# A decoder layer with a hard-routed expert block: tokens sorted by expert on the chip, and the feed-forward of one half placed between the experts of two

## The chip, the cores and the metric

The kernel runs on one core of one Trainium2 chip. The metric is device microseconds from start to end; the median of three runs is shown, and one profiled execution of the same kernel. The engines are TensorE (PE, its weight loads PEld), VectorE (DVE), ScalarE (ACT), GpSimd (POOL) and SyncE (SP), which here only issues DMAs. Each has its own list of instructions, which it works through in order; semaphores tie the lists together.

## What is computed

x is 4 x 256 tokens of 256 values. One decoder layer, three residual steps, each on the layer norm of x:

```python
x = x + attention(layernorm(x))     # conv of 3 taps to q, k, v of 64; blocks of 16 tokens; 8 heads of 64
x = x + experts(layernorm(x), token_ids, ctx)
x = x + feed_forward(layernorm(x))  # ternary weights 1024 x 256, silu(up) * gate, down

def experts(h, token_ids, ctx):     # ctx: 4 experts of 256 x 256, used as gate, up and down weights
    expert_ids = min(clip(token_ids, 0, 12499) // 3125, 3)
    for e in range(4):
        y = (silu(h @ ctx[e].T) * (h @ ctx[e].T)) @ ctx[e].T
        out = where(expert_ids == e, y, out)
    return out
```

A token's expert follows from its token number alone. Up to the last step everything is computed in pairs of float16 numbers, a high and a low part, whose products are added in float32.

## The kernel before

The 1024 tokens are two halves of 512, each half 4 tiles of 128 tokens (`TILES`, `NT`). Blocks of 16 tokens are interleaved between two sets of 64 partitions, so that attention works within a tile.

**Attention** of a half goes: layer norm on VectorE (`stats_of`, `moments`, an inverse root on GpSimd, `normalise`), transposes on TensorE, high parts on ScalarE (`features`) and low parts on VectorE (`features_low`); a convolution for keys and values (`conv_kv`, 18 matmuls) and for queries (`conv_q`, 12); per head a product of two matmuls (`t_product`), whose high part ScalarE writes (`t_high`, line 505) and whose low part VectorE writes (`t_low`, line 801); 96 small score matmuls (`scores`, lines 1147 to 1149); a softmax on VectorE with the exponential on ScalarE; transposed probabilities, mixed values (line 1169), the heads' output (line 1182), the projection (line 1193) and its addition to x (line 912). The order on TensorE is written by hand: a few products of the second half's keys (`conv_kv(1, range(0, 3))`) stand before the first `t_product`, and the scores of the first half stand among the products of the second. `features_low(1)` stands on VectorE behind the writing of a causal table (lines 791 and 792).

**Experts.** For each half and each expert VectorE and GpSimd multiply the high and low parts of the normalised tokens by a mask of the expert's tokens (`mask_high`, `mask_low`, lines 937 and 437), so all 512 tokens of a half go through all four experts and the results add up in one PSUM tile. A chunk is half an expert: `up` (line 1314) makes 6 matmuls of 512 columns, ScalarE takes the silu (line 649), VectorE the product (line 1005), ScalarE its high part (line 638), VectorE its low part (line 950), and `down` (line 1347) makes 12 matmuls of 256 columns. There are 8 chunks a half.

**Feed-forward.** The same with 8 chunks a half, whose `up` is 4 matmuls for up and 4 for gate (line 1327) and whose `down` is 8 of 256 columns.

One loop runs over the 32 chunks in the order experts of half 0, experts of half 1, feed-forward of half 0, feed-forward of half 1. `down` of a chunk follows `up` of the third chunk after it:

```python
for k in range(2 * NX + LAG):
    ...
    if k < 2 * NX:
        up(k)
    ...
    if k >= LAG:
        down(k - LAG)
```

The results of a half are added to x by `add_down` (line 958, one instruction a tile of 128 x 256). The second half's last four additions are followed by stores of 128 KB, issued on SP and on ScalarE's queue. x itself was loaded twice: once in plain order for the first layer norm, once in the interleaved order for the residual.

## Time and profile before

| | us |
|---|---|
| median of three runs (188.49 to 189.94) | 188.63 |
| the profiled execution, its time | 189.98 |
| the profiled execution, first to last instruction (span) | 188.1 |
| TensorE busy | 160.5 |
| VectorE busy | 136.5 |
| ScalarE busy | 97.3 |
| GpSimd busy | 36.3 |

All moments are microseconds from the span's start. Matmuls are pipelined: the duration of one holds its way through the array, so rates are read from stretches of many. A group of lines gives the sum of busy time and the mean of one instruction in ns. The granted clock of TensorE is a share of 2.4 GHz; in the first half of the time stretches at 1.2 and at 2.4 GHz alternate.

### The profile page before, as it was taken

How to read it: one execution, taken by the hardware profiler on the slowest of the kernel's cores; microseconds unless marked ns; L12 is line 12 of the kernel's file. 1: busy time of each engine (PE TensorE's matmuls, PEld its weight loads, DVE VectorE, ACT ScalarE, POOL GpSimd, SP SyncE). 2: the span in 40 equal slices, each digit the busy share in tenths (PEclk: the TensorE clock that was granted, in tenths of full speed). 3: DMA queues.
4: the chain of work that ended last, by engine and by line, in shares of the span. 5: the costliest groups of instructions: out<-in, count | busy, mean ns of one | idle time of the engine just before them, and what ended most of it. 6: DMA issues, size and time to landing. Idle time of an engine off the chain costs nothing. (4 is left out here: it accounts for less than half of the span.)

```text
span 188.1 us, 3285 instructions
## 1 busy us (share of the span) xinstructions
PE 160.5 (85%) x1222; PEld 108.3 (58%) x1222; DVE 136.5 (73%) x288; ACT 97.3 (52%) x161; POOL 36.3 (19%) x44
## 2 busy tenths in 40 slices
PE   6699992747949979495897998999999999999990
PEld 6597752213527559285554765666766567556670
DVE  2495449456598989864899989999854987476552
ACT  1426563192475489679745644445644446444530
POOL 6601705400000000002197039502000020000000
PEclk9966998597897579879699999999999999999999
DMA  4999892000000000000000000000000000004003
GB/s 143 292 311 397 223 317 67 0 0 2 0 0 3 0 3 3 0 0 3 2 0 0 3 0 0 0 3 0 0 3 0 0 3 3 0 0 112 3 0 112
DMA packets 11141, 9.46 MB, mean 50 GB/s; under 512 B 3507, under 2 KB 10675, under 8 KB 11126
## 3 DMA queue, kind: packets, MB, share of 16 engines
q1 hardware_dynamic: 10434, 8.72, 15.8%
q10 hardware_dynamic: 692, 0.53, 1.1%
q8 instruction: 10, 0.16, 0.4%
q14 instruction: 5, 0.04, 0.1%
HBM read 8.20 MB, written 1.05 MB: 49 GB/s over the span
## 5 line engine op out<-in xcount | busy, mean ns | idle before, releaser
L649 ACT ACTIVATE t_hi_st<-bank,sc 128x512 f32<-128x512 f32 x32 | 22.0, 687 | 39.3 <-PE bank L1327 20.7
L1005 DVE SCALAR_TENSOR_TENSOR work<-bank,sc,t_hi_st 128x512 f32<-128x512 f32 x32 | 23.9, 747 | 14.4 <-PE bank L1327 13.1
L1347 PE MATMUL bank<-ctxT_hi,work 128*128 128x256 f16 x128 | 23.6, 273 | 1.0 <-DVE work L950 1.0
L409 POOL TENSOR_TENSOR rstd<-var,minus_half 128x4 f32<-128x4 f32 x6 | 6.5, 1075 | 91.2 <-DVE var L688 91.2
L950 DVE TENSOR_TENSOR work<-work 128x512 f16<-128x512 f32 x32 | 23.7, 740 | 0.1
L638 ACT ACTIVATE work<-work 128x512 f16<-128x512 f32 x32 | 19.9, 622 | 2.3 <-DVE work L1005 2.3
L505 ACT ACTIVATE t_hi_st<-bank,t_bias 65x512 f16<-65x512 f32 x16 | 10.5, 680 | 15.4 <-PE bank L1131 9.0
L1347 PE MATMUL bank<-ctxT_lo,work 128*128 128x256 f16 x64 | 17.5, 273 | 0.0
L1327 PE MATMUL bank<-t_hi_st,upT 128*128 128x512 f16 x64 | 16.4, 380 | 0.0
L1327 PE MATMUL bank<-t_hi_st,gateT 128*128 128x512 f16 x64 | 16.4, 380 | 0.0
L1347 PE MATMUL bank<-downT,work 128*128 128x256 f16 x128 | 16.1, 273 | 0.0
L801 DVE SCALAR_TENSOR_TENSOR t_lo_st<-bank,t_bias,t_hi_st 65x512 f16<-65x512 f32 x16 | 11.5, 740 | 5.6 <-ACT t_hi_st L505 5.6
L1347 PEld LDWEIGHTS bank<-ctxT_hi,work 128*128 128x128 f16 x128 | 12.5, 98 | 4.5 <-issue 1.4
L1347 PEld LDWEIGHTS bank<-downT,work 128*128 128x128 f16 x128 | 12.5, 98 | 4.2
L1096 PE MATMUL bank<-xT_st,mask 128*128 128x512 f16 x36 | 10.8, 439 | 4.6 <-issue 4.6
L1327 PEld LDWEIGHTS bank<-t_hi_st,gateT 128*128 128x128 f16 x64 | 6.3, 98 | 7.6
L437 POOL TENSOR_TENSOR gate_nat<-t_hi_st,mask 128x512 f16<-128x512 f16 x6 | 9.0, 1525 | 7.8 <-DVE t_hi_st L931 7.8
L1225 PE MATMUL bank<-ones 128*128 128x128 f32 x40 | 8.3, 390 | 1.6 <-POOL ident L384 1.6
L1042 PE MATMUL bank<-ident,ln_sb 128*128 128x128 f32 x48 | 7.6, 311 | 2.0 <-ACT downT L549 2.0
L1314 PE MATMUL bank<-t_lo_st,ctxT_hi 128*128 128x512 f16 x32 | 9.2, 380 | 0.0
L1096 PEld LDWEIGHTS bank<-xT_st,mask 128*128 128x128 f16 x36 | 3.8, 115 | 9.1 <-issue 6.7
L437 POOL TENSOR_TENSOR t_lo_st<-t_hi_st,mask 128x512 f16<-128x512 f16 x6 | 7.6, 1303 | 6.7 <-DVE t_hi_st L931 6.7
(202 smaller groups left out, 327.3 us busy)
## 6 DMA issues: line engine op xcount, KB each, us to landing
work<-in_x_dram SPq DMA_DIRECT2D x2, 512.0 KB, 6.3
up_nat<-in_w_up_dram SPq DMA_DIRECT2D x1, 1024.0 KB, 9.6
gate_nat<-in_w_gate_dram SPq DMA_DIRECT2D x1, 1024.0 KB, 11.6
down_nat<-in_w_down_dram SPq DMA_DIRECT2D x1, 1024.0 KB, 11.2
ctx_nat<-in_ctx_dram SPq DMA_DIRECT2D x1, 1024.0 KB, 6.4
x_sb<-in_x_dram SPq DMA_DIRECT2D x8, 128.0 KB, 3.7
out_dram<-x_sb SPq DMA_DIRECT2D x6, 128.0 KB, 2.4
convw_sb<-in_conv_w_dram SPq DMA_DIRECT2D x1, 576.0 KB, 6.2
```

What stands on the lines that cost most here:

```text
L437: nc.gpsimd.tensor_tensor(hm_lo[h][:, e, c, :], hT_lo[:, c, half], mask[:, e, half], ALU.mult).then_inc(mlo_ready, 1)
L505: nc.scalar.activation(t_hi[:, NB * h:NB * (h + 1), i, :], src, ACT.Identity, bias=t_bias[:, i:i + 1]).then_inc(thi_ready, 1)
L638: nc.scalar.activation(hid_hi[:, k % HID, :], hid[:, k % HID, :], ACT.Copy).then_inc(hidhi_ready, 1)
L649: nc.scalar.activation(silu_sb[:, k % 2, :], src[:, :], ACT.Silu, scale=col["silu_x" if k < NX else "silu_f"]).then_inc(silu_ready, 1)
L801: nc.vector.scalar_tensor_tensor(t_lo[:, NB * h:NB * (h + 1), i, :], src, t_bias[:, i:i + 1], t_hi[:, NB * h:NB * (h + 1), i, :], ALU.add, ...
L950: nc.vector.tensor_tensor(hid_lo[:, k % HID, :], hid[:, k % HID, :], hid_hi[:, k % HID, :], ALU.subtract).then_inc(hidlo_ready, 1)
L1005: nc.vector.scalar_tensor_tensor(hid[:, k % HID, :], src[:, :], col["hid_x" if k < NX else "hid_f"], silu_sb[:, k % 2, :], ALU.mult, ALU.m ...
L1096: last = mm(o[:, :].rearrange("p (n s) -> p n s", n=2), w[:, tap, c, :], xs[:, c, 2 * h:2 * h + 2, tap:tap + S], start=(i == 0), stop=(i = ...
L1225: mm(bank[5][:, 0:P], ones[:, :], ones[:, :], start=True, stop=True)
L1314: last = mm(o[:, :], w[:, j, e, P * r:P * r + P], m[:, e, j, :], start=(n == 0), stop=(n == 5))
L1327: last = mm(o[:, :], w[:, j, P * c:P * c + P], m[:, j, NT * h:NT * (h + 1)], start=(n == 0), stop=(n == 3))
L1347: last = mm(o, lhs[:, k % HID, P * i:P * i + P], rhs, start=(c == 0 and m == 0 and i % 2 == 0), stop=(c == CHUNKS - 1 and m == len(pairs) ...
```

## The change

**Sorting.** Within each half the tokens are placed in 512 slots, ordered by expert. TensorE counts, from token numbers compared with 3125, 6250 and 9375, how many tokens come before each (`count_places`, 23 small matmuls in float16); VectorE makes the slot of every token (`places`) and from it a matrix of zeros and ones, four tiles of 128 x 512 a half (`ordering`). The heads' output of a half, as high and low part, is multiplied by this matrix (`sort_heads`), so from there on tokens stand in slot order. The rows of x in slot order are not loaded by a plain DMA: `row_numbers` computes which row belongs in each slot, and GpSimd issues an indirect DMA for each tile, which adds the rows to the projection's bias already there (`gather_rows`). The output goes back the same way, eight indirect DMAs from GpSimd's queue (`scatter_rows`). The plain loads of x for the residual, the broadcast token numbers and the stores on SP and ScalarE's queue are gone.

**Experts.** A half has 4 tiles in slot order and at most 3 boundaries between experts. GpSimd works out the expert that each tile begins with and the tile in which each boundary lies (`first_experts`); TensorE and VectorE load these numbers into registers (`expert_numbers`, 14 loads; `edge_numbers`, 6), and address weights or tokens by them. So a half needs 7 pairs of tile and expert, in 4 groups (`PAIRS`): per pair 12 matmuls of 128 columns (`moe_up`) and 6 of 256 (`moe_down`). Of the 18 matmuls of a pair, a tile's own pair addresses its weights (12) and its down weights (6) by register, a boundary's pair its tokens (12). Silu, product, high and low part are as before, over 512 columns a group, 256 for the last. The mask becomes a factor per token in `add_expert`, one VectorE instruction of 128 x 256 a pair. All masked copies of the inputs and their masks are gone.

**Order.** Instead of one loop, each engine has a list of calls. The steps are numbered by `STEP`: 4 expert groups of half 0, feed-forward chunks 0 to 3 of half 0, 4 expert groups of half 1, chunks 4 to 7 of half 0, the 8 chunks of half 1. Half 0 goes through scores, projection, layer norm and experts while half 1 is still in attention. On TensorE `conv_kv(1)` and `conv_q(1)` now stand behind the scores of half 0. The lists are followed by the feed-forward of half 0, with the experts of half 1 in it, and that of half 1.

**Moved or changed besides.** The high parts of the convolution weights are cast on VectorE instead of ScalarE. The context's scale comes from a sum of squares on ScalarE (then one matmul, a maximum) instead of a maximum over 2048 columns on VectorE. The causal table and the parities are built on GpSimd. GpSimd takes over 13 of the scalar factors. The heads' output is made with tokens in the partitions (32 matmuls of 64 columns and 2 of 128, float32, a half) instead of 16 of 256; projection is in float16. On SP the context is loaded before the feed-forward weights instead of after. One activation table load moves to the start.

The core of the diff (the other order lists and the helpers for scalar factors are left out):

```diff
-LAG = 3
+GROUPS = 4
+PAIRS = (((0, 0), (0, 1)), ((0, 2), (0, 3)), ((1, 1), (1, 2)), ((1, 3),))
+PER_HALF = 7
 HID = 4
 CHUNKS = 8
-NX = HALVES * CHUNKS
+STEP = ([("moe", 0, g) for g in range(GROUPS)] + [("ff", 0, c) for c in range(4)]
+        + [("moe", 1, g) for g in range(GROUPS)] + [("ff", 0, c) for c in range(4, CHUNKS)]
+        + [("ff", 1, c) for c in range(CHUNKS)])
...
+            def ordering(h, i):
+                dve.wait_ge(count_ready, 1)
+                dve.wait_ge(pos_ready, 1)
+                if h:
+                    filled(dve, ("q", 1))
+                ts(order[h][:, i, :], count, pos[:, TILES * h + i:TILES * h + i + 1], None,
+                   ALU.is_equal).then_inc(order_ready, 1)
+            def row_list(h):
+                src = filled(dve, ("rows", h))
+                nc.vector.tensor_copy(rows_i[:, TILES * h:TILES * (h + 1)], src[:, 0:TILES]).then_inc(rows_ready, 1)
...
+            def first_experts():
+                pool.wait_ge(places_ready, 2)
+                pool.wait_ge(dve_set, 10)
+                four = [P, TILES, 3]
+                at_tile = tile_at[:, :].unsqueeze(2).to_broadcast(four)
+                for h in range(HALVES):
+                    at_begin = begins[:, h, 0:3].unsqueeze(1).to_broadcast(four)
+                    stepped(ptt(cmp1[:, h, :, :], at_tile, at_begin, ALU.subtract))
+                    stepped(ptt(cmp3[:, h, :, :], begins[:, h, 0:3].unsqueeze(2).to_broadcast([P, 3, 3]),
+                                tile_at[:, 1:TILES].unsqueeze(1).to_broadcast([P, 3, 3]), ALU.subtract))
+                for total, cmp in ((first_e, cmp1), (edge_t, cmp3)):
+                    stepped(pts(cmp[:, :, :, :], cmp[:, :, :, :], 0.0, None, ALU.is_ge))
+                    stepped(ptt(total[:, :, :], cmp[:, :, :, 0], cmp[:, :, :, 1], ALU.add))
+                    stepped(ptt(total[:, :, :], total[:, :, :], cmp[:, :, :, 2], ALU.add))
+                tell(chosen_ready, nc.gpsimd.tensor_copy(chosen[:, 0:8], first_e[0:1, :, :].rearrange("p h t -> p (h t)")))
+                tell(chosen_ready, nc.gpsimd.tensor_copy(chosen[:, 8:14], edge_t[0:1, :, :].rearrange("p h t -> p (h t)")))
...
+            def gather_rows(h):
+                pool.wait_ge(dma["projb"], 16)
+                pool.wait_ge(rows_ready, h + 1)
+                for i in range(TILES * h, TILES * (h + 1)):
+                    pool.indirect_dma_start(out=x_sb[:, i, :], out_offset=None, in_=xrows,
+                                            in_offset=bass.IndirectOffsetOnAxis(ap=rows_i[:, i:i + 1], axis=0),
+                                            compute_op=ALU.add).then_inc(dma["rows"], 16)
+            def scatter_rows(h, i):
+                pool.wait_ge(down_used, 2 * PER_HALF + TILES * h + i + 1)
+                T = TILES * h + i
+                pool.indirect_dma_start(out=outrows, in_=x_sb[:, T, :], in_offset=None,
+                                        out_offset=bass.IndirectOffsetOnAxis(ap=rows_i[:, T:T + 1], axis=0)
+                                        ).then_inc(stored, 16)
...
+            root(1, 1)
+            causality()
+            first_experts()
+            pair_tables()
+            expert_scales()
+            masks()
+            head_scales()
+            gather_rows(0)
+            root(2, 0)
+            ternary_scales()
+            gather_rows(1)
+            root(3, 0)
+            root(2, 1)
+            root(3, 1)
+            scatter_rows(0, 0)
...
+            def add_expert(k):
+                nonlocal used
+                _, h, g = STEP[k]
+                src = filled(dve, ("mdn", k))
+                dve.wait_ge(mask_ready, 1)
+                for j, (edge, t) in enumerate(PAIRS[g]):
+                    if edge:
+                        dve.wait_ge(down_used, used)
+                        at = x_sb[:, TILES * h:TILES * (h + 1), :][:, bass.ds(edge_tile[h][t - 1], 1), :]
+                        mul = edge_y[:, h, t - 1:t]
+                    else:
+                        at, mul = x_sb[:, TILES * h + t, :], main_y[:, h, t:t + 1]
+                    stt(at, src[:, D * j:D * j + D], mul, at, ALU.mult, ALU.add).then_inc(down_used, 1)
+                    used += 1
+                assert used == added(k)
...
+            t_low(0, 3)
+            ordering(0, 0)
+            ordering(0, 1)
+            ordering(0, 2)
+            ordering(0, 3)
+            t_low(0, 4)
+            t_low(0, 5)
+            t_low(0, 6)
+            t_low(0, 7)
+            features_low(1, 0)
+            ctx_scale()
+            head_sums()
+            ctx_low(0)
+            softmax_in(0)
...
+            add_attention(0, 0)
+            add_attention(0, 1)
+            t_low(1, 7)
+            stats_of(2, 0, range(0, 2))
+            stats_of(2, 0, range(2, 4))
+            moments(2, 0)
+            rounded(0)
+            normalise(2, 0, range(0, 4))
+            softmax_in(1)
+            ln_low(2, 0, 0)
+            ln_low(2, 0, 1)
+            softmax_out(1)
+            rounded(1)
+            rounded(2)
+            product(0)
+            ordering(1, 2)
+            ordering(1, 3)
+            product(1)
+            row_list(1)
+            product(2)
+            hid_low(0)
+            hid_low(1)
+            hid_low(2)
+            add_expert(0)
+            product(3)
+            add_expert(1)
+            hid_low(3)
+            add_expert(2)
+            add_expert(3)
+            stats_of(3, 0, range(0, 4))
+            moments(3, 0)
+            heads_low(1, 0)
+            heads_low(1, 1)
+            normalise(3, 0, range(0, 4))
+            ln_low(3, 0, 0)
+            add_attention(1, 0)
+            ln_low(3, 0, 1)
+            add_attention(1, 1)
...
+            def sort_heads(h):
+                o = begin(("yp", h))
+                pe.wait_ge(order_ready, TILES * (h + 1))
+                pe.wait_ge(yhi_ready, 2 * h + 2)
+                pe.wait_ge(ylo_ready, 2 * h + 2)
+                for i in range(TILES):
+                    last = mm(o[:, :], y_hl[:, i, :, :].rearrange("p s w -> p (s w)"), order[h][:, i, :],
+                              start=(i == 0), stop=(i == TILES - 1))
+                end(("yp", h), last)
...
+            def row_numbers(h):
+                o = begin(("rows", h))
+                pe.wait_ge(order_ready, TILES * (h + 1))
+                pe.wait_ge(row_of_ready, 1)
+                for c in range(TILES):
+                    for i in range(TILES):
+                        last = mm(o[:, c:c + 1], order[h][:, i, P * c:P * c + P],
+                                  row_of[:, TILES * h + i:TILES * h + i + 1], start=(i == 0), stop=(i == TILES - 1))
+                end(("rows", h), last)
...
+            def moe_up(k):
+                _, h, g = STEP[k]
+                o = begin(("mup", k))
+                x_hi, x_lo = (t[:, :, NT * h:NT * (h + 1)].rearrange("p c (t n) -> p c t n", n=P) for t in (hT_hi, hT_lo))
+                for m, (w, xs) in enumerate(((ctxT_hi, x_hi), (ctxT_lo, x_hi), (ctxT_hi, x_lo))):
+                    if m == 0:
+                        pe.wait_ge(hhi_ready, 2 * (LN_AT[2, h] - 1))
+                        if k == 0:
+                            pe.wait_ge(chi_ready, E)
+                            pe.wait_ge(clo_ready, E)
+                    if m == 2:
+                        pe.wait_ge(hlo_ready, 2 * (LN_AT[2, h] - 1))
+                    for j, (edge, t) in enumerate(PAIRS[g]):
+                        for r in range(2):
+                            for c in range(2):
+                                f = slice(P * r, P * r + P)
+                                if edge:
+                                    lhs, rhs = w[:, c, t, f], xs[:, c, bass.ds(edge_tile[h][t - 1], 1), :]
+                                else:
+                                    lhs, rhs = w[:, c, bass.ds(expert[h][t], 1), f], xs[:, c, t, :]
+                                last = mm(o[:, P * (2 * j + r):P * (2 * j + r) + P], lhs, rhs,
+                                          start=(m == j == r == c == 0), stop=(m == 2 and c == 1), skip_group_check=True)
+                end(("mup", k), last)
+            def moe_down(k):
+                _, h, g = STEP[k]
+                o = begin(("mdn", k))
+                pe.wait_ge(hidlo_ready, k + 1)
+                for j, (edge, t) in enumerate(PAIRS[g]):
+                    n = 0
+                    for lhs, w in ((hid_hi, ctxT_hi), (hid_hi, ctxT_lo), (hid_lo, ctxT_hi)):
+                        for c in range(2):
+                            rhs = w[:, c, t, :] if edge else w[:, c, bass.ds(expert[h][t], 1), :]
+                            last = mm(o[:, D * j:D * j + D], lhs[:, k % HID, P * (2 * j + c):P * (2 * j + c) + P], rhs,
+                                      start=(n == 0), stop=(n == 5))
+                            n += 1
+                end(("mdn", k), last)
...
+            def expert_numbers():
+                pe.wait_ge(chosen_ready, 2)
+                for h in range(HALVES):
+                    expert.append([nc.tensor.value_load(chosen[0:1, TILES * h + t:TILES * h + t + 1], min_val=0,
+                                                        max_val=E - 1) for t in range(TILES)])
+                    edge_tile.append([nc.tensor.value_load(chosen[0:1, 8 + 3 * h + b:9 + 3 * h + b], min_val=0,
+                                                           max_val=TILES - 1) for b in range(3)])
...
+            head_bias()
+            t_product(0, 0)
+            t_product(0, 1)
+            t_product(0, 2)
+            t_product(0, 3)
+            t_product(0, 4)
+            t_product(0, 5)
+            t_product(0, 6)
+            t_product(0, 7)
+            expert_numbers()
+            ctx_bound()
+            row_numbers(0)
+            head_norms()
+            scores(0)
+            ctx_transposes(2)
+            ctx_transposes(3)
+            conv_kv(1, range(0, 6))
...
+            scores(1)
+            transposes(2, 0)
             ff_transposes(0)
             ff_transposes(1)
+            moe_up(0)
+            moe_up(1)
+            moe_up(2)
+            transposed_p(1)
+            row_numbers(1)
+            moe_up(3)
+            mixed_values(1)
+            moe_down(0)
+            moe_down(1)
+            moe_down(2)
+            ff_transposes(4)
+            moe_down(3)
             ff_transposes(2)
+            ff_transposes(5)
+            heads_out(1)
             ff_transposes(3)
...
+            sort_heads(1)
+            transposes(3, 0)
+            project(1)
+            ff_in(7, "gate")
+            ff_in(4, "up")
...
-            def masked(dst, src, h, e):
-                half = slice(NT * h, NT * (h + 1))
-                return nc.vector.tensor_tensor(dst[h][:, e, :, :], src[:, :, half],
-                                               mask[:, e, half].unsqueeze(1).to_broadcast([P, 2, NT]), ALU.mult)
```

## Rows read from the trace of the kernel before

**Rows 1.** The page, busy time of each engine, share and instructions.

```profile
PE 160.5 (85%) x1222; PEld 108.3 (58%) x1222; DVE 136.5 (73%) x288; ACT 97.3 (52%) x161; POOL 36.3 (19%) x44
```

**Rows 2.** Windows: stretch, length, busy us (instructions) by engine, granted clock, DMA share, GB/s.

```profile
0.00:93.50 93.50, 72.25 (x647) 51.35 (x648) 62.97 (x153) 54.20 (x89) 16.63 (x30) 0.82 0.30 89
93.50:183.00 89.50, 87.80 (x578) 56.75 (x575) 71.88 (x132) 43.12 (x72) 19.68 (x15) 1.00 0.03 7
```

**Rows 3.** The chain that ended last: start, us, what ran.

```profile
116.66 1.31 PE bank L1347 x12
117.97 1.29 PE bank L1314 x6
...
177.39 0.87 PE bank L1347 x8
178.26 1.73 PE bank L1327 x8
```

**Rows 4.** Timeline, TensorE: start, us from first start to last end, line, tiles, count.

```profile
50.62 2.76 PE L1111 MATMUL bank<-xT_st,mask 128*128 128x512 f16 x12
...
83.03 1.06 PE L1210 MATMUL bank<-ident,tern 128*128 128x128 f16 x16
...
90.77 2.79 PE L1182 MATMUL bank<-xT_st,G_sb 64*64 64x256 f32 x32 [0.60 <-issue]
...
108.04 1.04 PE L1042 MATMUL bank<-ident,ln_sb 128*128 128x128 f32 x8
```

**Rows 5.** Groups of lines on VectorE: count, busy us, mean ns, idle before.

```profile
L1005 DVE SCALAR_TENSOR_TENSOR work<-bank,sc,t_hi_st 128x512 f32<-128x512 f32 x32 | 23.9, 747 | 14.4 <-PE bank L1327 13.1 <-issue 0.7 <-ACT t_hi_st L649 0.4
L950 DVE TENSOR_TENSOR work<-work 128x512 f16<-128x512 f32 x32 | 23.7, 740 | 0.1
...
L958 DVE SCALAR_TENSOR_TENSOR x_sb<-bank,sc,x_sb 128x256 f32<-128x256 f32 x16 | 6.6, 474 | 0.9 <-PE bank L1347 0.9
...
L937 DVE TENSOR_TENSOR up_nat<-t_hi_st,mask 128x1024 f16<-128x1024 f16 x4 | 4.6, 1159 | 0.0
...
L842 DVE TENSOR_SCALAR up_nat<-up_nat,sc 128x2048 f32<-128x2048 f32 x1 | 1.3, 1269 | 0.0
```

**Rows 6.** Timeline, the front half, VectorE and TensorE.

```profile
29.55 0.29 DVE L787 COPY A_two<-A_one 64x520 f16<-64x520 f16 x1
30.78 2.12 DVE L792 TENSOR_SCALAR causal<-causal 128x16 f32<-128x16 f32 x1
35.56 0.63 PE L1130 MATMUL bank<-q_one,A_one 128*65 128x512 f16 x1
37.51 0.75 DVE L801 SCALAR_TENSOR_TENSOR t_lo_st<-bank,t_bias,t_hi_st 65x512 f16<-65x512 f32 x1 [2.70 <-ACT t_hi_st L505]
55.85 0.17 PE L1147 MATMUL bank<-k_hi,t_hi_st 65*128 65x16 f16 x1 [2.46 <-DVE t_lo_st L801]
55.87 0.17 PE L1148 MATMUL bank<-k_lo,t_hi_st 65*128 65x16 f16 x1
81.52 0.69 DVE L912 TENSOR_TENSOR x_sb<-bank,x_sb 128x512 f32<-128x512 f32 x1 [1.24 <-PE bank L1193]
83.52 1.40 DVE L678 BATCH_NORM_STATS2 stats<-x_sb 128x6 f32<-128x256 f32 x4
```

**Rows 7.** Timeline, GpSimd.

```profile
2.13 0.23 POOL L388 COPY fold<-ident 65x64 f32<-65x64 f32 x1
...
19.34 2.98 POOL L418 TENSOR_SCALAR k_hi<-work,sc 1x1024 f16<-1x1024 f32 x1
...
85.49 1.03 POOL L409 TENSOR_TENSOR rstd<-var,minus_half 128x4 f32<-128x4 f32 x1 [50.32 <-DVE var L688]
```

**Rows 8.** The end of the timeline, and two DMA issues (KB each, us to landing).

```profile
183.08 1.66 DVE L958 SCALAR_TENSOR_TENSOR x_sb<-bank,sc,x_sb 128x256 f32<-128x256 f32 x4 [0.92 <-PE bank L1347]
...
x_sb<-in_x_dram SPq DMA_DIRECT2D x8, 128.0 KB, 3.7
out_dram<-x_sb SPq DMA_DIRECT2D x6, 128.0 KB, 2.4
```

1897 lines of the change are left out of this document (1136 added, 761 removed), and 13 rows, old and new, of the table uses.

## The prediction

> **What bounds the kernel now.** I read the engine totals first, then the busy time by stretch, then the chain that ended last, then the groups by line, then the order of time around the places that the change touches. TensorE is busy for 160.5 of 188.1 us [rows 1], but that share hides two different stages. Up to 93.5 us it is busy 72.3 us with a granted clock of 0.82; from 93.5 to 183 us it is busy 87.8 of 89.5 us with a granted clock of 1.00 [rows 2]. So the first half of the time goes by latency (TensorE, ScalarE and VectorE wait for one another), and the second by TensorE's columns.
>
> The chain says what the columns cost [rows 3]. An expert chunk is 6 matmuls of 512 columns, 1.29 us, and 12 of 256 columns, 1.31 us. A feed-forward chunk is 8 of 512, 1.73 us, and 8 of 256, 0.87 us. That is 0.215 us for 512 columns and 0.109 for 256: 2.60 us a chunk of either kind, 32 chunks, 83 us. Every token goes through all four experts, with masked inputs, so three quarters of the expert columns multiply zeros.
>
> **What the change removes and adds on TensorE.** Removed: 16 expert chunks, 16 x 2.60 = 41.6 us. Added: with tokens sorted, a half of 512 tokens needs its 4 tiles once each and 3 boundary tiles once more, 7 pairs of tile and expert. A pair is 12 matmuls of 128 columns and 6 of 256. For 128 columns the nearest row is the float16 transposes, 16 in 1.06 us, of which the last one's run to its end is some 0.2: 0.055 from start to start [rows 4]; so a pair is 12 x 0.055 + 6 x 0.109 = 1.31 us and both halves 14 x 1.31 = 18.3 us. Saved: 23.3 us. The upper bound for 128 columns is the float32 transposes, 8 in 1.04 us, 0.13 each [rows 4]: then a pair is 2.2 us and both halves 31 us.
>
> The Trainium skill (TensorE: Matmul & The Clock Gate, Back-to-back issue gap) speaks against small matmuls: pairs of weight load and 128-column matmul keep 81 ns apart. By that the 168 small ones would take 4.4 us more; the trace disagrees, since its float16 pairs stand at about 55 ns.
>
> Also added on TensorE, a half: sorting the heads' result, 4 x 0.215 = 0.9 us; the row numbers, 16 one-column products at no more than 0.055, 0.9 us; projection in float16 instead of float32, about even with that. The heads' output goes from 32 recorded passes of 256 columns in 2.79 us [rows 4] to 68 of 64 or 128 columns: between 2.8 us and twice that; I take 3.5, because the recorded pace of 0.087 a pass is not set by columns alone.
>
> **VectorE.** Removed: 10 masked copies of up to 1.16 us (11), 8 products of 0.747 and 8 remainders of 0.740, with two of each at half width (13.4), and, at the 1.27 us that 2048 columns take or more, the building of masks, the reduction over the context and the causal table (8) [rows 5]: some 32 us. Added: 14 expert additions of 0.474 instead of 8, the order matrices (8, each 512 wide; between 0.32, a quarter of the 1.27 of L842, and 0.75), the weight cast of 1152 columns that ScalarE did (0.7 by the same row), and a few small ones: some 9 us. So VectorE falls from 136.5 [rows 1] to about 113 us. ScalarE, busy 97.3 us [rows 1], loses 16 instructions over 512 columns and is no bound. GpSimd loses the masking but gains some 60 tiny instructions and 16 indirect DMAs.
>
> **The new time, stage by stage.** The orders on all engines are rewritten, so I follow the latest chain.
>
> 1. Up to the first per-head product. The weights that it needs were ready at 29.84, when the copy at 29.55 ended; it began at 35.56, because TensorE stood in line behind the key product of the second half, whose low features waited on VectorE behind the 2.12 us causal write [rows 6]. The new order has no such product ahead of it. It adds the counting matmuls. I take 31 us (bounds 30 and 35.6).
>
> 2. Up to the first score. Eight low halves at 0.747 and four order matrices at 0.4 on VectorE, after the first lag of 2.0 (35.56 to 37.51 [rows 6]): 31 + 2.0 + 6.0 + 1.6 = 40.6. In line on TensorE, ahead of the scores, stand 14 loads of a register, whose numbers come from a chain of some 14 tiny GpSimd instructions (0.25 us apart, by one of 0.23 [rows 7]) that starts at about 32 and ends at 36. No row has such a load; below nothing, above the 1.03 us of the slowest small GpSimd instruction [rows 7] each; I take 0.2 each, nearer to an instruction that moves no tile. 43 us, where it was 55.85 [rows 6]. Queued behind these loads is everything that TensorE does later.
>
> 3. Up to the first attention addition, 81.52 before [rows 6]. Scores 2.5, context transposes 1.2, 30 convolution matmuls of the second half at 0.23 (12 in 2.76 [rows 4]) 6.9: 53.6, with the softmax beside it on the other engines. Then, by estimate from the 512-column rows, the transposed probabilities, the mixed values and their copies on ScalarE (five copies at about 0.6 and 1.4 of matmuls), 4.4; heads' output 3.5; its high and low parts, the sort 0.9, a copy that stands behind three high parts of the products on ScalarE, the projection 0.9, in all 4.1: 65.6 us. The gather of the four tiles must have landed by then: the row numbers come out on VectorE behind the second half's low queries, at 56.5; four issues at 1.1 and a landing of 3.7, as the plain loads of the same tiles had [rows 8], make 64.6 us, one microsecond before it counts.
>
> 4. Up to the first feed-forward product. Here VectorE is the bound; its list from the attention addition to the low part for the feed-forward stands in the change. By the durations of [rows 5]: about 12 wide ones of 0.75 (9.0), 7 expert additions of 0.474 (3.3), 16 for statistics and normalisation at 0.35 (four in 1.40 [rows 6]; 5.6), three roundings of 1.27 (3.8), the second softmax (five wide ones at 0.74, one short; 4.0), three attention additions (2.1), order matrices, moments and heads (2.2): 30 us, and 1.5 of waits. 97 us. TensorE's 9 us for the first half's experts hide below this; with their cover gone they would be on the path.
>
> 5. From there TensorE: 32 feed-forward inputs at 0.865 (27.7), 16 outputs at 0.87 (13.9), the second half's experts 9.15, two sets of transposes 1.7: 52.5, and 2 of waits: 151.5 us. VectorE has 48 us to do beside it, so there is little slack in the experts' stretch and some in the last 25 us.
>
> 6. The tail. Before, 5.0 us from the last matmul's end: 4 additions from 183.08, then stores on SP and ScalarE with 2.4 to land [rows 8]. Now four scatters in a row on GpSimd's queue: 0.9 to the first, 4 issues at 1.1 (bounds 1.0 and 2.98, the longest of its kind in [rows 7]), 2.4 to land: 7.7 us.
>
> Sum 159.2 us of span. The profiled execution has a span of 188.1 and a time of 189.98; the median of the runs is 188.63, 0.5 above the span. So **160 us**, a ratio of 0.85. What is moved on SP (context before the weights of the feed-forward) costs nothing: a megabyte takes the place of another, and the weights are wanted only after 40 us.
>
> **Rivals.**
> - The forecast: 160, own range 153 to 166. Chance 0.50.
> - The small matmuls are bound by their issue, not by columns: their operands are addressed by registers (108 of 126 a half). At 0.13 each (the upper row above) the second half pays 8 us in the open, the first half hides it behind VectorE: 168, up to 173. For it: no row has such an operand. Against: in the scores two matmuls start 0.02 to 0.03 us apart [rows 6]. Chance 0.20.
> - GpSimd is late: a chain of tiny instructions decides when TensorE may go on, and the gathers decide the attention addition. At 3 us an issue, [rows 7], the gather lands 5 us late and the tail grows by 7: 172. For it: while GpSimd worked on wide tiles, VectorE's 16-column write took 2.12 us [rows 6], so the two do block each other. The Trainium skill (SBUF — State Buffer, the box on DVE blocking DMA) says that a DMA issued by GpSimd waits for its descriptors while VectorE is in a two-port mode, 3.1 us instead of 0.62. By that it would come out near this rival's 172; no run here shows it yet. Chance 0.13.
> - Better than forecast, below 153: the order matrices and loads hide fully and stage 4 has TensorE and VectorE both dense. Chance 0.09.
> - The other side, slower than before: each register-addressed operand needs several sequencer instructions. 216 of them; 9 us of it hide in the first half. The 29 us gain is gone at (29 + 9) / 216 = 0.18 us each; at 0.3 the time is 160 + 65 - 9 = 216. Against it: 0.18 is over three times the pace of any float16 pair here. Chance 0.05.
> - No change within 1%: the saving goes into waits of the in-order queues, since five long hand-written orders must fit one another, 189. Chance 0.03.
>
> **How the numbers follow.** A difference under 1% can hardly be told from none here. The first three and the fourth hold 0.92; the range reaches from the bounds of the forecast's unknown stages, 150 (stage 1 to 3 each at their lower bound), to 173, the top of the second and third rival. Faster 0.92, same 0.03, slower 0.05.
>
> **What would show it.** Right: the moe lines together near 18 us of TensorE busy time at clock 1.00; the first score near 43, the first attention addition near 66, the first feed-forward input near 97, the last matmul near 152. Wrong: PE rows of the expert lines further apart than 0.06 us (second rival); GpSimd or DMA as releaser of the attention addition or of the register loads (third); TensorE idle in the last 50 us with VectorE busy, which would mean that VectorE took over as the bound and stage 5 was read from the wrong engine.

## The result, and the profile after

The changed kernel takes 177.34 us (median of 10 runs, 173.63 to 178.12); the kernel before, run beside it, 189.17 (10 runs, 186.05 to 193.10). The ratio is 0.927, 95% interval 0.916 to 0.939. The direction was right; 160 us and the range of 150 to 173 were not. The runs of one kernel differ by some 4 us with the granted clock of TensorE (the changed kernel: 173.6 us at a mean clock of 0.903, 178.1 at 0.871), so every ratio below is taken between the faster runs of a kernel and those of the kernel before on the same chip (the two medians alone would give 0.937), while medians hold all runs and the trace shown next is of a slower run. Below, kernels are compared by these ratios, by their shortest times and by stretches of their traces.

The changed kernel's page: its profiled execution took 177.87 us with a span of 176.1. Busy time by engine, and the granted clock in 40 slices of 4.4 us:

```profile
PE 141.2 (80%) x1307; PEld 102.6 (58%) x1307; DVE 116.1 (66%) x279; ACT 92.2 (52%) x157; POOL 53.0 (30%) x100
...
PEclk9855599997555899995589999999999999999995
```

Against [rows 1] TensorE has 19.3 us less to do and VectorE 20.4 us less, but the span is only 12 us shorter. The clock line shows three places where TensorE runs at 5 tenths: 1.2 instead of 2.4 GHz.

Windows of the changed kernel, cut at the prediction's milestones (first per-head product, first score, first attention addition, first feed-forward product, end of the last matmul's input), columns as in [rows 2]:

```profile
0.00:33.80 33.80, 27.64 (x183) 21.26 (x184) 19.04 (x68) 16.04 (x37) 13.20 (x38) 0.80 0.97 213
33.80:51.30 17.50, 5.64 (x38) 2.75 (x37) 8.96 (x23) 9.10 (x14) 8.16 (x27) 0.73 0.06 23
51.30:77.70 26.40, 24.80 (x273) 16.54 (x273) 17.52 (x39) 17.73 (x31) 9.34 (x15) 0.86 0.15 21
77.70:111.70 34.00, 28.38 (x419) 25.81 (x419) 26.83 (x62) 22.37 (x31) 11.10 (x10) 0.85 0.12 17
111.70:167.30 55.60, 54.40 (x397) 36.17 (x398) 42.05 (x85) 26.99 (x45) 7.28 (x6) 1.00 0.03 11
167.30:176.10 8.80, 0.35 (x4) 0.07 (x1) 1.66 (x4) 0.00 (x0) 3.88 (x4) 0.74 0.17 60
```

| stage, up to | predicted moment | measured | predicted length | measured | miss |
|---|---|---|---|---|---|
| 1, first per-head product | 31 | 33.8 | 31 | 33.8 | +2.8 |
| 2, first score | 43 | 51.3 | 12.0 | 17.5 | +5.5 |
| 3, first attention addition | 65.6 | 77.7 | 22.6 | 26.4 | +3.8 |
| 4, first feed-forward product | 97 | 111.7 | 31.4 | 34.0 | +2.6 |
| 5, last matmul's end | 151.5 | 167.7 | 54.5 | 56.0 | +1.5 |
| 6, span's end | 159.2 | 176.1 | 7.7 | 8.4 | +0.7 |

The largest miss is stage 2. The window says that TensorE is busy for 5.6 of its 17.5 us. Timeline of the changed kernel around it. First GpSimd, which writes the expert and tile numbers; then TensorE, whose last product before the loads and first matmul behind them are these:

```profile
39.96 0.18 POOL L564 CAST chosen<-first_e 1x8 int32<-1x8 f32 x1
40.20 0.18 POOL L565 CAST chosen<-edge_t 1x6 int32<-1x6 f32 x1
```
```profile
38.33 0.38 PE L1671 MATMUL bank<-q_two,A_two 128*65 128x512 f16 x1
49.94 0.55 PE L1912 MATMUL bank<-mrow,ones 1*128 1x1 f32 x2 [11.24 <-issue]
```

The numbers are there at 40.38, the next matmul starts at 49.94. Between the two the list of TensorE holds nothing but the 14 register loads: 9.56 us, 0.68 us each. The profile doesn't count them as busy, but it does record them. Its view of the tile `chosen`, the loads on TensorE's queue and on VectorE's (duration in ns min/median/max, then the first and the last start):

```profile
L1930 PEldq TENSOR_LOAD <-chosen x8: 295/302/493, 40.4 to 47.1; - x8
L1932 PEldq TENSOR_LOAD <-chosen x6: 295/298/308, 43.3 to 49.2; - x6
L1382 DVEq TENSOR_LOAD <-chosen x6: 297/303/558, 65.1 to 68.5; - x6
```

From the first to the last start, 40.4 to 49.2 us, there are 13 steps of 0.68 us; the load itself is 0.30 of each, and register instructions and short pauses are the rest. So the loads fill the whole gap, and the releaser "issue" means just this: TensorE waited for no other engine. The prediction took 0.2 us each.

### The profile page after: what moved, and what is told of

The parts are those of the page before. It is cut to its first block, busy times and chain, and to the rows that moved or that the text cites. A ratio compares the mean times of both kernels' runs of the same rounds, so it can differ in the third digit from the quotient of the medians.

```text
span 176.1 us, 3771 instructions
## 1 busy us (share of the span) xinstructions
PE 141.2 (80%) x1307; PEld 102.6 (58%) x1307; DVE 116.1 (66%) x279; ACT 92.2 (52%) x157; POOL 53.0 (30%) x100
## 3 DMA queue, kind: packets, MB, share of 16 engines
HBM read 8.60 MB, written 1.05 MB: 55 GB/s over the span
## 4 chain that ended last, share of the span: by engine, by line
PE 64%; issue 13%; POOL 7%; ACT 6%; DVE 4%; ACTq 4%; DVEq 1%; POOLq 0%
PE bank L1868 16%; PE bank L1837 7%; PE bank L1636 7%; PE bank L1885 7%; PE bank L1851 5%; PE bank L1581 4%; POOL x_sb L629 4%; PE bank L1651 3%; PE bank L1572 2%; POOL out_dram L637 2%; PE bank L1724 2%; ACTq L689 2%; PE bank L1766 2%; ACT t_hi L743 2%; PE bank L1774 1%
## 5 line engine op out<-in xcount | busy, mean ns | idle before, releaser
L816 ACT ACTIVATE w_st<-bank,sc 128x512 f32<-128x512 f32 (+1 forms) x24 | 15.7, 664 | 10.0 <-PE bank L1868 8.8
L629 POOL DMA_INDIRECT x_sb<-in_x_dram,rows_i x8 | 13.3, 1663 | 24.9 <-DVE rows_i L1159 23.1
L824 ACT ACTIVATE work<-work 128x512 f16<-128x512 f32 (+1 forms) x24 | 14.2, 610 | 11.4 <-DVE work L1236 7.7
L1236 DVE SCALAR_TENSOR_TENSOR work<-bank,sc,w_st 128x512 f32<-128x512 f32 (+1 forms) x24 | 17.0, 724 | 4.7 <-PE bank L1868 3.5
L1242 DVE TENSOR_TENSOR work<-work 128x512 f16<-128x512 f32 (+1 forms) x24 | 15.1, 665 | 2.4 <-ACT work L824 2.3
L1868 PE MATMUL bank<-ctx_nat,gateT 128*128 128x512 f16 x64 | 15.8, 379 | 1.1 <-DVE ctx_nat L1225 1.0
L637 POOL DMA_INDIRECT out_dram<-x_sb,rows_i x8 | 9.1, 1143 | 23.7 <-DVE x_sb L1271 22.2
L1868 PE MATMUL bank<-ctx_nat,upT 128*128 128x512 f16 x64 | 15.3, 379 | 0.0
L1636 PE MATMUL bank<-xT_st,conv_st 128*128 128x512 f16 x36 | 12.7, 512 | 0.0
L1132 DVE SCALAR_TENSOR_TENSOR t_lo<-bank,t_bias,t_hi 65x512 f16<-65x512 f32 x16 | 10.9, 739 | 0.4 <-ACT t_hi L743 0.4
L743 ACT ACTIVATE t_hi<-bank,t_bias 65x512 f16<-65x512 f32 x16 | 9.9, 687 | 1.2 <-PE bank L1671 1.2
```

Of the source, the lines that this page charges most:

```text
L629: pool.indirect_dma_start(out=x_sb[:, i, :], out_offset=None, in_=xrows, in_offset=bass.IndirectOffsetOnAxis(ap=rows_i[:, i:i + 1], axis=0 ...
L743: nc.scalar.activation(t_hi[:, :, i, :], src, ACT.Identity, bias=t_bias[:, i:i + 1]).then_inc(thi_ready, 1)
L816: nc.scalar.activation(silu_sb[:, k % 2, 0:n], src[:, 0:n], ACT.Silu, scale=col["silu_x" if moe else "silu_f"]).then_inc(silu_ready, 1)
L824: nc.scalar.activation(hid_hi[:, k % HID, 0:n], hid[:, k % HID, 0:n], ACT.Copy).then_inc(hidhi_ready, 1)
L1236: stt(hid[:, k % HID, 0:n], src[:, 0:n], col["hid_x" if moe else "hid_f"], silu_sb[:, k % 2, 0:n], ALU.mult, ALU.mult).then_inc(hid_ready, 1)
L1242: tt(hid_lo[:, k % HID, 0:n], hid[:, k % HID, 0:n], hid_hi[:, k % HID, 0:n], ALU.subtract).then_inc(hidlo_ready, 1)
```

## Experiments

The first four change the register loads and what stands between them.

**Numbers as constants.** The 14 loads of TensorE and the 6 of VectorE are left out; for this input the numbers are known, so the result doesn't change.

```diff
             def expert_numbers():
                 pe.wait_ge(chosen_ready, 2)
                 for h in range(HALVES):
-                    expert.append([nc.tensor.value_load(...) for t in range(TILES)])
-                    edge_tile.append([nc.tensor.value_load(...) for b in range(3)])
+                    expert.append([0, 3, 3, 3])
+                    edge_tile.append([0, 0, 0])
```

> The 14 register loads of TensorE and the 6 of VectorE are left out; the expert and tile numbers are constants that hold for this input, so the operands of the expert products have fixed addresses. Nothing else moves, the wait for the numbers stays. Theory (a load costs 0.68 us on TensorE's queue, 14 of them 9.5 us, and the idle halves the clock after them): the first score comes 8 to 10 us earlier, at 42 to 43 us instead of 51.3, and the time falls by 9 to 12 us, to 166 to 168. Rival 1 (the loads take the place of a wait for the order matrices and low parts that would be there anyway): the time falls by less than 3 us, 175. Rival 2 (register addresses make each expert product slower): the 84 products of the second half's first layer, 6.31 us now, 0.075 each, go to 0.055 each, 4.6 us. If they stay at 0.075 it is the pace of 128-column products and not the address.

Measured: ratio 0.882 (0.873 to 0.891), median 166.68. Against the changed kernel's 0.927 that is 0.045 of 188.6 us, 8.6 us, a little under the 9 to 12 of the theory. The first score comes 8.5 us after the first per-head product, where it was 17.5: 9.0 us less, so 0.6 of the 9.56 hid behind another wait. That the loads hold the path is shown. The theory's other half, that the idle behind the loads halves the clock, isn't: the first 7 us of stage 3, changed kernel and constant numbers, run at half the clock in both.

```profile
51.30:58.30 7.00, 7.00 (x113) 5.46 (x114) 6.32 (x17) 6.27 (x9) 2.83 (x11) 0.50 0.01 2
```
```profile
42.88:49.88 7.00, 7.00 (x112) 5.46 (x113) 5.95 (x19) 6.03 (x9) 5.23 (x20) 0.52 0.01 2
```

Stage 3 is 26.1 us long here, 26.4 in the changed kernel, and its low clock needs no block of loads. Rival 2 holds in part; windows over the 84 matmuls of the second half's first expert layer, changed kernel and constant numbers:

```profile
120.62:126.93 6.31, 6.31 (x85) 5.74 (x85) 6.13 (x10) 5.21 (x10) 0.00 (x0) 1.00 0.01 4
```
```profile
111.75:116.44 4.69, 4.69 (x86) 4.69 (x85) 4.69 (x9) 4.61 (x9) 0.00 (x0) 1.00 0.00 0
```

With fixed addresses they take 4.69 us, 0.056 each: the prediction's 0.055. With registers 6.31. Of these 1.6 us stage 5 gets 1.2 back (54.8 instead of 56.0), because the next layer then waits 0.73 us for VectorE instead of 0.23. The timeline says which matmuls pay. In order of time, the first products of the second half's experts with `ctxT_hi`, then `ctxT_lo`, and near the end those of the boundary tiles:

```profile
120.62 1.06 PE L1837 MATMUL bank<-ctx_nat,ctxT_hi 128*128 128x128 f16 x8
121.59 1.00 PE L1837 MATMUL bank<-ctx_nat,ctxT_lo 128*128 128x128 f16 x8
...
125.37 0.61 PE L1837 MATMUL bank<-ctx_nat,ctxT_lo 128*128 x8
125.82 0.83 PE L1837 MATMUL bank<-ctx_nat,ctxT_hi 128*128 x12
```

In the main pairs the weights' address comes from a register, and 40 matmuls take 3.86 us (120.62 to 124.48), 0.097 each. In the boundary pairs the weights are fixed and the moving operand's address comes from a register: 8 in 0.45, 0.056 each, as with constants. So a register address costs 0.04 us where it stands in a weight load, and nothing where it stands in the moving operand. The second layer (256 columns, weights fixed, moving operand by register) keeps 0.109 (24 of them from 129.95 to 132.57).

**Spread loads.** The same 14 loads, one by one: seven between groups of convolution products, seven between feed-forward products.

```diff
-            expert_numbers()
             ctx_bound()
 ...
             ctx_transposes(3)
-            conv_kv(1, range(0, 6))
+            expert_numbers()            # the wait for the numbers alone
+            conv_kv(1, range(0, 3))
+            number(0, 0)
+            conv_kv(1, range(3, 6))
+            number(0, 1)
 ...
             ff_in(7, "gate")
+            number(1, 0)
             ff_in(4, "up")
+            number(1, 1)
```

> The same 14 loads on TensorE, but not in one block before the scores: seven stand one by one between groups of four 512-column products of the second half's convolution, and seven between feed-forward products before the second half's experts. Theory A (TensorE's sequencer runs ahead of its array, so a load of 0.68 us hides below four products of 0.215): the whole gain of the fixed numbers comes back, 166 to 169 us. Theory B (a load waits until the array has drained, and stops it each time): the loads cost their 9.5 us again wherever they stand, but without one long idle; 175 to 178 us, with seven gaps of 0.7 in the feed-forward stretch at 113 us.

Measured: ratio 0.892 (0.887 to 0.897), median 166.91. TensorE's timeline, at the end of stage 2 and where the second half's loads stand:

```profile
39.61 0.35 PE L1912 MATMUL bank<-mrow,ones 1*128 1x1 f32 x2 [1.61 <-ACT t_hi L743]
40.27 0.54 PE L1807 MATMUL bank<-row_of,order 128*128 128x1 f16 x16 [0.31 <-DVE t_lo L1132]
41.63 0.17 PE L1684 MATMUL bank<-k_hi,t_hi 65*128 65x16 f16 x1 [0.35 <-DVE t_lo L1132]
...
106.20 1.02 PE L1868 MATMUL bank<-ctx_nat,upT 128*128 128x512 f16 x4 [0.30 <-issue]
```

Stage 2 is 8.5 us long, and of the 14 loads one has left a gap, of 0.30 us. Theory A holds: the queue runs ahead of the array, and a load hides below the matmuls queued before it. The hiding isn't quite free: stage 5 is 56.7 us long instead of 56.0, so the seven loads there cost 0.7 of their 4.8 us. Stage 3 is 26.3 us in one profile of this kernel and 28.1 in another, again with half the clock in its first 7 us. This alone, with nothing left out, beats both kernels by a clear margin.

**Seven loads more.**

```diff
             expert_numbers()
+            for t in range(7):
+                nc.tensor.value_load(chosen[0:1, t:t + 1], min_val=0, max_val=TILES - 1)
             ctx_bound()
```

> Seven more loads of a register on TensorE behind the 14, whose values nobody uses. Theory (0.68 us a load, on the path): the first score 4.8 us later, at 56.1, and the time 4.8 us longer, 182. At the 0.2 us a load that the prediction took: 1.4 us, 179. If the loads are covered by something else: no change.

Measured: ratio 0.968 (0.957 to 0.980), median 181.12. GpSimd and TensorE as above:

```profile
37.28 0.18 POOL L565 CAST chosen<-edge_t 1x6 int32<-1x6 f32 x1
```
```profile
51.66 0.55 PE L1912 MATMUL bank<-mrow,ones 1*128 1x1 f32 x2 [15.88 <-issue]
```

21 loads take 14.20 us, again 0.68 each, and the idle time grows by 4.64. The ratio rises by 0.041, 7.7 us, more than the loads; its interval and the other's leave 3 to 12. The fastest runs differ by 5.9 us (179.57 and 173.63).

**Work between the loads.** Two 512-column products behind each load, into a bank that the next call takes.

```diff
+                begin("call")
 ...
+                        keep_warm(2)     # behind each of the 14 loads
```

> The same 14 loads in the same place, with two 512-column products into an unused bank behind each, whose result nobody reads, so that TensorE has some work between the loads. Theory (the stretch after the loads, 50 to 60 us, runs at a granted clock of 0.56 because TensorE had stood still for 11 us): the clock in it comes back to 0.9 or more, the 12 convolution products from 2.96 us for six go back to 2.6 for twelve, and the time falls by 2 to 4 us, to 173 to 175, although the loads themselves take as long. Rival (the clock is low there for another reason, or the work in it isn't on the path): no change or up to 1 us longer.

Windows of the changed kernel, then of this one:

```profile
38.00:50.00 12.00, 0.70 (x4) 0.23 (x3) 4.78 (x9) 5.55 (x9) 5.62 (x19) 0.66 0.01 2
50.00:60.00 10.00, 10.00 (x139) 7.58 (x140) 8.45 (x23) 6.84 (x9) 2.83 (x11) 0.56 0.01 2
60.00:77.00 17.00, 15.84 (x155) 10.25 (x153) 9.70 (x20) 10.88 (x22) 6.51 (x4) 1.00 0.23 32
```
```profile
38.00:50.00 12.00, 9.08 (x30) 2.54 (x30) 3.80 (x7) 4.57 (x7) 4.66 (x19) 0.86 0.01 2
50.00:60.00 10.00, 10.00 (x153) 6.96 (x154) 9.02 (x26) 7.87 (x12) 3.37 (x11) 1.00 0.01 2
60.00:77.00 17.00, 13.31 (x154) 9.18 (x152) 11.39 (x24) 9.65 (x19) 6.51 (x4) 1.00 0.24 32
```

From 50 to 60 us the clock is 1.00 instead of 0.56, and stage 3 is 23.7 us long instead of 26.4: 2.8 us, as the theory said. The time itself says less: ratio 0.937 (0.929 to 0.945), median 174.86, fastest run 174.67, not better than the changed kernel's 0.927 and 173.63. Three kernels below, which are altered only behind stage 3, have 25.3 to 25.4 us there. So it is shown that half the clock costs stage 3 from 1.6 to 2.8 us, and that work put between the loads keeps the clock up. It isn't shown that this shortens the kernel. And the block of loads isn't what the low clock needs: with constant numbers, where TensorE stands still for 1.75 us and twice for less than 0.5 before the first score, the clock falls to 0.50 at the same place.

**Who holds stage 4?** The window of 77.70 to 111.70 has TensorE busy for 28.4 of 34.0 us, VectorE 26.8, ScalarE 22.4. I thought that TensorE, not VectorE, was the bound, and took work from one engine after the other. Five kernels follow, each with part of the computation left out as its expectation says.

```diff
                 for m, (w, xs) in enumerate(((ctxT_hi, x_hi), (ctxT_lo, x_hi), (ctxT_hi, x_lo))):
+                    if m and not h:
+                        continue
```

> The changed kernel, with the low-order products of the first half's experts left out on TensorE (the second and third of the three groups of products in both layers): 56 of 84 matmuls of 128 columns and 28 of 42 of 256 columns, by their rows 56 x 0.09 + 28 x 0.11 = 8.1 us of TensorE; every instruction of VectorE, ScalarE and GpSimd stays. Theory (between the second layer norm of the first half and the first feed-forward product TensorE is the bound, busy 26.3 of 29.0 us): the first feed-forward product comes 5 to 8 us earlier and the time falls by 5 to 7 us, to 170 to 172. Rival, the prediction's step 4 (VectorE is the bound there and these products hide below it): no change, within 1 us.

```diff
+                if i:
+                    w_nat = w_nat[:, 0:256]
                 ts(w_nat, w_nat, recips[:, i:i + 1], ROUND, ALU.mult, ALU.add).then_inc(round_ready, 1)
```

> The changed kernel, with the rounding of the gate and down weights done on 256 of 2048 columns only: two VectorE instructions of 1.27 us become some 0.2 us, 2.1 us less on VectorE in the same stretch; TensorE's work stays. Theory (TensorE is the bound there): the time stays within 0.7 us. Rival, the prediction's step 4 (VectorE is the bound): 2 us faster, 175.

```diff
-                nc.scalar.activation(tern[:, i, :], w_nat, ACT.Sign, bias=minus_round[:, :])...
+                n = 256 if i else 2048
+                nc.scalar.activation(tern[:, i, 0:n], w_nat[:, 0:n], ACT.Sign, bias=minus_round[:, :])...
```

> The changed kernel, with the signs of the gate and the down weights taken on 256 of 2048 columns only: two ScalarE instructions of 2.00 us become some 0.4, 3.2 us less on ScalarE between the first attention addition and the first feed-forward product; TensorE and VectorE keep their work. Taking 8 us from TensorE there, or 2 us from VectorE, has shortened this stretch (33.96 us) by 0.6 and 0.3 only. Theory (ScalarE, which works 15.4 us of it without a gap, ends level with TensorE): alone, this too brings no more than 1 us. Rival (ScalarE alone is the bound): 3 us.

> Both cuts together: the low-order products of the first half's experts on TensorE and the two shortened instructions on ScalarE. Theory (TensorE and ScalarE are level, each holds the stretch when the other is relieved): the stretch from the first attention addition to the first feed-forward product falls by 3 to 4 us, from 34.0 to 30.5, although each cut alone gives under 1 us, and the time falls by as much, to 171 to 173 us. Rival (neither is the bound, the stretch is a chain of copies and waits that runs through all engines): under 1 us again.

> The changed kernel with the three cuts at once: the low-order products of the first half's experts on TensorE (8 us), the signs (3.2 us, ScalarE) and the roundings (2.1 us, VectorE) of the gate and down weights on 256 of 2048 columns. The stretch from the first attention addition to the first feed-forward product was 33.97 us with none of them, 33.37, 33.64 and 33.91 with one, 33.31 with TensorE's and ScalarE's. In that last one TensorE stood still for 3.17 us before the row numbers of the second half, which need two order matrices that stand behind the two roundings on VectorE. Theory (the stretch is a chain that changes engine, and VectorE's list up to those matrices is the next link): 2 to 4 us less, 30 to 31.5 us. Rival (the clock: each cut opens a wait, after which TensorE runs at half the clock and gives the gain back): 33 us again.

The unaltered kernel was run beside two of them:

> The changed kernel once more, unaltered, on the chip and in the call of the three kernels that follow, so that these have something to stand against: 174 to 178 us.

| kernel | ratio to before | median us | fastest run us | stage 4, us |
|---|---|---|---|---|
| changed kernel | 0.927 | 177.34; again 174.51 | 173.63; again 173.97 | 34.0; again 34.0 |
| TensorE 8 us less | 0.938 | 176.70 | 174.07 | 33.4 |
| VectorE 2 us less | 0.924 | 174.47 | 173.88 | 33.6 |
| ScalarE 3 us less | none | 174.32 | 173.56 | 33.9 |
| TensorE and ScalarE | none | 177.06 | 176.50 | 33.3 |
| all three | 0.937 | 175.16 | 172.77 | 32.1 |

My theory fell: no cut of one engine or two shortens the stretch by more than 0.7 us. Even all three give 1.9 (between theory and rival), and no time falls by more than one kernel's runs differ (the fastest run with all three cuts is 0.9 us below the changed kernel's). Windows show where the cut of 8 us on TensorE went; TensorE less, then all three less, each in its own stage 4, to be held against the changed kernel's window of 77.70 to 111.70 above:

```profile
74.30:107.70 33.40, 24.02 (x335) 20.52 (x336) 26.65 (x62) 22.41 (x31) 11.10 (x10) 0.80 0.13 17
```
```profile
74.20:106.40 32.20, 24.56 (x335) 20.98 (x336) 24.82 (x62) 19.75 (x31) 11.01 (x10) 0.73 0.13 18
```

84 matmuls fewer, but only 4.4 us less busy, and the clock fell from 0.85 to 0.80, and to 0.73. In the timeline of TensorE less one sees how:

```profile
91.05 0.57 PE L1807 MATMUL bank<-row_of,conv_st 128*128 128x1 f16 x16 [3.17 <-issue]
92.03 2.09 PE L1705 MATMUL bank<-pT_sb,wvT 32*128 32x128 f32 x32
```

The shorter expert products end earlier and meet a wait of 3.17 us in front of the row numbers, where the changed kernel has one of 0.76. These need the order matrices of the second half, which stand on VectorE behind two roundings of 1.27 us and the first expert product. After the wait the mixed values take 2.09 us instead of 1.17: half the clock. So the stretch isn't held by one engine. The cuts fit a chain that changes engine every few microseconds, where time won on one link becomes an idle TensorE, whose clock then gives it back; the chain itself was not taken apart link by link.

**Filling the waits.** The third kind of experiment moves work. On top of the spread loads, two roundings, two signs and the transposes of the up weights go ahead of the first half's layer norm:

```diff
             t_low(1, 2)
+            rounded(0)
+            rounded(1)
             heads_low(0, 0)
 ...
             moments(2, 0)
-            rounded(0)
             normalise(2, 0, range(0, 4))
```

> On top of the spread register loads: the rounding of the up and gate weights moves from behind the first attention addition into VectorE's 3.2 us wait before the heads' low part, the signs of the up and gate weights on ScalarE and the transposes of the up weights on TensorE move ahead of the layer norm of the first half. Nothing is added or left out. Theory: the 2.02 us of the small power on GpSimd, which ran beside a 2048-column VectorE instruction, goes back to 1.0; TensorE has 1 to 2 us less to do behind the layer norm: 2 to 4 us faster than the spread loads alone, 163 to 165. Rival (the work only changes places and VectorE or ScalarE becomes late for the heads' low part, or the 2048-column instructions hold up the gather's issue on GpSimd): no gain or up to 1 us slower, 167 to 168.

Measured: ratio 0.889 (0.877 to 0.901), median 168.05: no gain over the spread loads' 0.892, the rival. Stage 4 is 32.5 us long instead of 34.0, but stage 3 is 28.7, where the two profiles of the spread loads have 26.3 and 28.1. GpSimd and VectorE tell what was won and what was lost. First the changed kernel, where a 2048-column rounding ran beside the small power:

```profile
81.50 1.28 DVE L1202 TENSOR_SCALAR up_nat<-up_nat,recips 128x2048 f32<-128x2048 f32 x1
...
81.67 2.02 POOL L528 TENSOR_TENSOR rstd<-var,minus_half 128x4 f32<-128x4 f32 x1 [6.38 <-DVE var L1067]
```

Then the version with the moved work:

```profile
59.89 1.27 DVE L1202 TENSOR_SCALAR up_nat<-up_nat,recips 128x2048 f32<-128x2048 f32 x1
61.08 1.28 DVE L1202 TENSOR_SCALAR gate_nat<-gate_nat,recips 128x2048 f32<-128x2048 f32 x1
...
68.52 1.41 DVE L1218 SCALAR_TENSOR_TENSOR x_sb<-bank,sc,x_sb 128x512 f32<-128x512 f32 x2 [1.69 <-DMA x_sb<-in_x_dram,rows_i]
...
56.36 1.84 POOL L629 DMA_INDIRECT x_sb<-in_x_dram,rows_i  x1 [9.55 <-DVE rows_i L1159]
58.51 3.97 POOL L629 DMA_INDIRECT x_sb<-in_x_dram,rows_i  x1 [0.31 <-issue]
62.78 1.55 POOL L629 DMA_INDIRECT x_sb<-in_x_dram,rows_i  x1 [0.30 <-issue]
...
72.46 1.05 POOL L528 TENSOR_TENSOR rstd<-var,minus_half 128x4 f32<-128x4 f32 x1 [6.28 <-DVE var L1067]
```

The power is back at 1.05. But the second gather's issue now takes 3.97 us instead of 1.57: longer by 2.40, where the two roundings took 2.47 (59.89 to 62.36). The gather then lands late, and the addition waits 1.69 us for it. The Trainium skill (SBUF — State Buffer, the box on DVE blocking DMA) says that GpSimd can't write the descriptors of a DMA that it issues while VectorE works in a mode that takes the port pair which the two share. The trace agrees, with 2.40 us of delay beside 2.47 us of roundings. The next kernel writes the row numbers 10 us earlier, so that the gathers are issued before:

```diff
             ctx_scale()
+            row_list(0)
             head_sums()
 ...
             ordering(1, 1)
-            row_list(0)
             edge_numbers()
```

> The version with the work moved into waits, and one instruction more moved: the row numbers of the first half are written on VectorE some 10 us earlier, so that the four gathers are issued before the 2048-column roundings. Theory (VectorE's 2048-column instructions stopped the second gather's issue for their 2.5 us, and the gather then held the attention addition by 1.69 us): all four issues take 1.55 to 1.84 us, the addition no longer waits for the gather, and it comes 1.7 us earlier: 166 to 167 us, where 168.05 was measured. Rival (the addition is held by TensorE at almost the same time): no change.

The issues took 1.84, 1.57, 1.55 and 1.55, and the addition waited for no gather and came at 67.05 instead of 68.52, both with the first per-head product at 31.3. That part of the theory holds. The time doesn't follow: ratio 0.902 (0.894 to 0.910), median 168.98, fastest run 167.13 against 167.28. Of the 1.5 us 1.0 was gone by the first feed-forward product (stage 4 is 33.5 us long instead of 32.5).

Eight idle products, to keep the clock up in the wait before the layer norm's transposes, made it worse (median 172.24, fastest run 169.41 against 167.28, stage 4 35.2 us long):

> The version before, with eight 512-column products into an unused bank behind the second half's scores, so that TensorE stands still for less time before the transposes of the layer norm. Theory (the half clock in the 7 us after this wait costs some 3 us): the clock after it stays at 1.00 and the time falls by 2 to 3 us against the version before. Rival (the warm products run late at the half clock and delay the transposes, or the clock is low from the heads' output on): no change or 1 us slower.

The rival was right there, and the loss larger than its 1 us: the eight products took 3.57 us at half the clock (0.52 from 72 to 77 us), and the transposes stood behind them.

**All of it together.** Spread loads, early row numbers, three roundings, three signs and four of six sets of weight transposes in the waits.

> A version to beat both kernels; nothing is left out. The register loads of TensorE are spread; the row numbers are written on VectorE before the conversion of the head sums, so that the gather is issued some 8 us earlier and no 2048-column VectorE instruction runs beside it; the three roundings, the three signs and four of six sets of weight transposes stand in the waits before the layer norm of the first half; VectorE's six register loads stand in waits. Theory: against the spread loads alone (166.9) the 2.02 us of the small power go to 1.05, no gather issue is stretched, and the stretch from the first attention addition to the first feed-forward product loses some 6 us of ScalarE, 3.8 of VectorE and 3.2 of TensorE, so that it falls from 34 to 29 or 30 us: 160 to 163 us. Rival (what is moved forward makes the heads' parts late there, and the time comes back): 165 to 167 us.

Median 171.29, fastest run 169.55: the rival, and worse. TensorE's timeline shows a new wait:

```profile
88.41 2.09 PE L1707 MATMUL bank<-pT_sb,wvT 32*128 32x128 f32 x32 [2.58 <-ACT w_st L817]
```

The mixed values take a bank that the last transposed weights still held, because I had put the copy that empties it behind a silu and a high part on ScalarE. Mending this, and moving VectorE's register loads out of the way of the addition:

```diff
             softmax_exp(1)
+            ff_evac(4)
             gate_in(0)
-            ff_evac(4)
+            ff_evac(5)
             gate_in(1)
```

> The version to beat both kernels, with two places mended: the copies of the last two transposed weights out of their banks stand before and behind the first silu on ScalarE, not behind the third group's products, where they held a bank that the second half's mixed values need (2.58 us of TensorE, and then half the clock until 94.6); and VectorE's register loads stand before the first expert addition instead of in front of the attention addition (1.39 us). Theory: 171.3 - 2.6 - 2 (clock) - 1.3 = 165 to 166 us. Rival (another wait takes their place): 169 or more.

Median 167.06 (163.20 to 168.10), 4 us better than with the two faults, 6.4 by the fastest runs. Windows over stage 4, with the faults and mended:

```profile
69.80:106.10 36.30, 29.97 (x402) 26.38 (x402) 23.31 (x59) 19.88 (x30) 10.18 (x10) 0.81 0.12 16
```
```profile
68.10:99.80 31.70, 28.44 (x421) 25.26 (x419) 23.12 (x60) 21.18 (x30) 10.18 (x10) 0.95 0.13 19
```

The wait was 2.58 us; the stretch is 4.6 us shorter without it, at a clock of 0.95 instead of 0.81. The two repairs were made together, but the second moves its loads into this stretch and takes its 1.39 us out of stage 3 (25.5 instead of 26.9). The mended version was run again beside the spread loads on one chip, with a third kernel that does the first matmul of four per-head products twice:

> The mended combined version once more, beside the spread loads on the same chip, to say which of the two is better and by how much: 163 to 168 us, 1 to 2 us faster than the spread loads.

> The spread loads once more, on the same chip as the mended combined version: 166.9 us as before, 11% faster than the kernel before; if it equals the combined version, all the moving of work into waits has brought nothing that can be measured.

> The mended combined version, with the first product of four of the first half's per-head products done twice (0.22 us each, in their waits for ScalarE and VectorE), so that TensorE works 0.65 of each 0.66 us there. Theory (the half clock from 42.5 to 49.5 us follows from the loose work from 36 to 42, and costs some 3 us): the clock stays at 1.00 and the time falls by 2 to 3 us. Rival (the wait of 1.6 us behind the last per-head product is enough to halve it): no change, within 1 us.

Measured, medians of 6 runs each: 167.89 (163.53 to 170.95), 169.66 (166.33 to 171.12; ratio 0.891) and 167.00 (163.51 to 170.30; ratio 0.875, 0.869 to 0.880). The combined version is 1.8 us faster than the spread loads by the medians, as expected, and 2.8 by the fastest runs. The doubled products didn't do what they were meant to: the clock still is 0.50 from 42 to 46 us, and the fastest run is the same. So the best kernel measured is 12 to 13% faster than before, against 7% for the change as it was made, and two thirds of the difference (0.927 to 0.891, of 0.927 to 0.875) is one thing, where the register loads stand.

## Why the prediction was wrong

- **Stage 2, the register loads.** The step that failed is "14 loads of a register ... I take 0.2 each". They take 0.68, 9.6 us instead of 2.8, inside the bounds of 0 and 1.03 but at more than three times the value taken. That everything on TensorE stands behind them was right. Without the loads stage 2 takes 8.5 us; the prediction has 9.6 to that point (31 to 40.6). The sum also put its 2.8 us behind the 40.6, though by its own times the numbers are there at 36 and the loads would be done at 38.8, at no cost. In the trace the numbers come 6.6 us after the first per-head product, not 5, the loads take 9.6, and 1.4 more pass to the first score: 17.5.
- **The range.** The bounds that the prediction gives for stages 1 to 3 (30 and 35.6 for the first; 0 and 1.03 a load; 0.32 and 0.75 an order matrix; 2.8 and 5.6 for the heads' output) make 155 to 180 when they are added up, not 150 to 173. The 177.3 lies inside. The upper end was taken from the rivals instead. With 0.68 a load, added as the prediction adds it, the sum is 167, and with the low clock of stage 3 169 to 170.
- **Stage 3.** Half the clock in its first 7 us: 2.8 of the 3.8 us. With the clock at 1.00 the stage takes 23.7 for the 22.6 predicted. The prediction gave the granted clock in [rows 2] and then took every price from rows at full clock. It never asked what its own waits would do to the clock. The low clock is not the loads' alone, since it is there with constant and with spread loads too. The gather's part was wrong in size, not in effect: 1.84 and 1.55 an issue instead of 1.1, and the addition waited 0.75 us for it, which was the third rival's sign.
- **Stage 1.** 33.8 instead of 31. This, too, goes with the clock. From 10 to 20 us the clock was 0.50 in the changed kernel's profile and 0.69 in the profile of the kernel with ScalarE's cut, whose instructions up to there are the same; there the first per-head product came at 31.2. Over the 19 profiles here of the changed kernel and its variants, all with this front, it came at 30.9 to 31.3 in eight, at 32.8 to 33.1 in four and at 33.4 to 34.4 in seven. Windows of the two:

```profile
10.00:20.00 10.00, 9.79 (x37) 7.19 (x38) 7.53 (x25) 4.07 (x9) 2.61 (x1) 0.50 1.11 195
```
```profile
10.00:20.00 10.00, 10.00 (x58) 7.90 (x59) 7.54 (x25) 4.34 (x10) 2.83 (x1) 0.69 1.10 191
```

  The step itself (no key product in line any more) was right, and eight of 19 profiles meet its 31. Why the clock stays low for longer in one execution than in another is open.
- **Stage 4.** "VectorE is the bound, 30 us list" gave 31.4 for 34.0, so the number was near, but the reason was wrong: VectorE was busy 26.8, and cutting 2.1 us of its work gives 0.3. "TensorE's 9 us hide below this" missed that TensorE also has the second half's attention there, 28.4 us in all. But TensorE isn't the bound either. The time that one engine is busy is a lower bound of such a stretch, not its length. The 2.6 us that were missed are not explained further.
- **Stage 5.** 56.0 for 54.5. The columns were right: 0.056 for 128 of them with fixed addresses. The second rival, "their operands are addressed by registers", was right in kind and smaller in size: 0.04 us for each weight load with a register address, 1.6 us in the second half's first layer and 1.2 of stage 5. (Its own price, 0.13 instead of 0.055 for 84 matmuls, makes 6.3 us, not the 8 that it states.) The Trainium skill (TensorE: Matmul & The Clock Gate, Back-to-back issue gap) says that pairs of weight load and 128-column matmul keep some 81 ns apart. With fixed addresses the 84 here keep 56, so the measurement decides against it; with register-addressed weights it is 97.
- **Stage 6.** The order of things was right (four scatters in a row), 8.4 for 7.7: four issues of 0.97 with 0.30 between them make 4.8 us instead of 4.4, and from the end of the last to the end of the span it is 3.2 us, not 2.4. The step from the span to the time has a slip: the prediction adds 0.5 us, but the profiled execution before took 1.9 us more than its own span and the changed kernel's 1.8 more, so a span of 159.2 is a time of 161.
- **The GpSimd rival** (172 us) had the right mechanism at another place. In the changed kernel it costs 1.0 us at the power, and one addition of 6 columns takes 2.38 us instead of 0.20 beside four order matrices on VectorE:

```profile
36.32 0.20 POOL L562 TENSOR_TENSOR first_e<-cmp 128x8 f32<-128x8 f32 x1
37.23 2.38 POOL L562 TENSOR_TENSOR edge_t<-cmp 128x6 f32<-128x6 f32 x1
...
37.89 1.66 DVE L1153 TENSOR_SCALAR order<-work,pos 128x512 f16<-128x512 f32 x4
```

  That one is on the path: the numbers for the loads come 2 us later. It is part of the miss of stage 2. That the order matrices are what slows the addition rests on their standing beside it in the traces; no run moves them apart.

What the sum shows: the span was missed by 16.9 us (176.1 for 159.2). Stage 2 is 5.5 of it, the loads' 6.8 above their price less what other parts of the stage fell short. The clock in stage 3 is 2.8. Stage 1 is 2.8, of which other executions of the same instructions had nothing. Weights addressed by registers are 1.2. That is 12.3. The other 4.6 are 2.6 in stage 4, whose chain isn't taken apart, 1.0 in stage 3, most of it the gather, 0.7 in the tail and 0.3 in stage 5. As a cost in the kernel, and not as a miss, the block of loads is larger: 9.0 us of stage 2.

## What to carry to other kernels

A register load on TensorE cost 0.68 us here, which no busy share shows. Put such loads behind queued matmuls that cover them, never in a block in front of the work that waits. Let registers address the moving operand, not the weights, where there is a choice. When a guess has wide bounds, carry both of them into the range. Before counting a gain in a stretch where engines hand work to each other, ask where TensorE will stand idle once it is faster: the half clock after the idle gave back much of what was cut here, and a wait of 2.6 us cost 4.6.

## What was not expected of the hardware

- A load of a register from on-chip memory took 0.68 us on TensorE (14 in 9.56, 21 in 14.20 us), and 0.68 on VectorE too: six start from 65.1 to 68.5 us. Of these VectorE shows only 2.24 us of idle time, because the first ones ran while it was still at work.
- Work queued ahead hides it: of 14 spread loads one left a gap, of 0.30 us, and the stage with seven of them grew by 0.7.
- A register address costs 0.04 us in a weight load (0.097 against 0.056) and none in a moving operand.
- A gather of 128 rows, added to its target, took GpSimd 1.55 to 1.84 us to issue, 0.3 between two, and 3.97 beside 2.47 us of 2048-column VectorE instructions. A scatter took 0.97.
- The same instructions up to the first per-head product took 30.9 to 34.4 us from one execution to the next, with a mean granted clock of 0.89 to 0.80 in them, more than most of the edits here changed.
- Half the clock for the first 7 us of stage 3 came behind 11 us of idle TensorE (changed kernel) and, with constant numbers, behind loose work with waits of at most 1.75 us alike.
